# Four-layer gated cross-attention stack: order of the first scores and the second group's query product while two sixteen-head attentions fill

**Profiler page.** One profiled execution on the slowest core, in us unless ns is written; L12 is line 12 of the kernel. 1 busy time (PEld: TensorE's weight loads), 2 busy tenths in 40 slices (PEclk: granted clock), 3 DMA queues, 4 the chain that ended last, 5 costly groups with the idle time before them and its releaser, 6 DMA issues. The chain is left out here.

```text
span 838.5 us, 20816 instructions
## 1 busy us (share of the span) xinstructions
PE 708.2 (84%) x7954; PEld 488.7 (58%) x7954; DVE 565.4 (67%) x1436; ACT 408.0 (49%) x733; POOL 392.6 (47%) x884
## 2 busy tenths in 40 slices
PE   2489899998999999999798557258999999688884
PEld 1256676775666666666587214136767676476663
DVE  3688777865677766656378688436787786557673
ACT  3266677764222232221465228255767776445551
POOL 7587555753004001010563104856656746558863
PEclk9999999999999999999999658568999999979997
DMA  4645433104444224460110000153333320001011
GB/s 134 176 136 183 133 91 100 55 3 103 103 102 99 68 42 100 102 127 2 35 42 1 0 0 2 34 141 103 102 91 93 100 79 3 14 13 51 26 39 38
DMA packets 63170, 60.13 MB, mean 72 GB/s; under 512 B 4496, under 2 KB 54368, under 8 KB 62816
## 3 DMA queue, kind: packets, MB, share of 16 engines
q1 hardware_dynamic: 62352, 54.85, 25.7%
q10 hardware_dynamic: 720, 3.95, 1.3%
HBM read 31.26 MB, written 2.36 MB: 40 GB/s over the span
## 5 line engine op out<-in xcount | busy, mean ns | idle before, releaser
L82 POOL TENSOR_SCALAR n_eps_var<-n_mv 128x4 f32<-128x4 f32 (+1 forms) x30 | 11.8, 393 | 197.7 <-DVE n_mv L73 183.5
L662 ACT ACTIVATE m_silu<-ps_s 128x512 f32<-128x512 f32 x64 | 38.2, 597 | 117.4 <-PE ps_e L700 115.9
L302 DVE TENSOR_REDUCE a_rowmax<-a_ps_s 128x8 f32<-128x1024 f32 x64 | 78.2, 1222 | 21.0 <-PE a_ps_s L404 19.5
L302 DVE TENSOR_REDUCE a_rowmax<-ps_s 128x8 f32<-128x1024 f32 x64 | 78.1, 1220 | 20.7 <-PE ps_s L404 19.6
L623 DVE TENSOR_TENSOR m_prod<-m_silu,ps_e 128x512 f32<-128x512 f32 x64 | 43.8, 684 | 52.2 <-ACT m_silu L662 52.2
L344 ACT ACTIVATE a_probs<-a_ps_e 128x1024 f32<-128x1024 f32 x64 | 65.6, 1025 | 26.5 <-PE a_ps_e L422 23.1
L344 ACT ACTIVATE a_probs<-ps_e 128x1024 f32<-128x1024 f32 x64 | 65.6, 1025 | 26.3 <-PE ps_e L422 23.0
L699 PE MATMUL ps_s<-m_xs,wp 128*128 128x512 f32 x128 | 67.1, 607 | 0.0
L700 PE MATMUL ps_e<-m_xs,wp 128*128 128x512 f32 x128 | 65.9, 596 | 0.0
L275 POOL TENSOR_TENSOR a_negmax<-a_zeros,a_rowmax 128x16 bf16<-128x16 f32 x64 | 14.3, 223 | 83.2 <-DVE a_rowmax L302 83.2
L628 DVE TENSOR_TENSOR m_hid<-m_prod,a_parts_t 128x512 f32<-128x512 f32 x64 | 44.3, 693 | 7.0
(11 more groups left out here) (385 smaller groups left out, 1903.7 us busy)
## 6 DMA issues: line engine op xcount, KB each, us to landing
a_parts_t<-a_k_parts SPq DMA_DIRECT2D x96, 128.0 KB, 2.5
a_parts_t<-a_q_parts SPq DMA_DIRECT2D x96, 128.0 KB, 2.6
a_parts_t<-combine SPq DMA_DIRECT2D x16, 768.0 KB, 10.0
a_ctx_b<-ctx_t SPq DMA_DIRECT2D x16, 256.0 KB, 3.2
a_parts_t<-combine SPq DMA_DIRECT2D x16, 256.0 KB, 3.9
x<-x_in SPq DMA_DIRECT2D x8, 256.0 KB, 4.1
a_cs<-ctx_t SPq DMA_DIRECT2D x8, 256.0 KB, 2.8
t_cs<-ctx_t SPq DMA_DIRECT2D x8, 256.0 KB, 3.0
```

The source lines that it names most:

```text
L302: dve.tensor_reduce(self.rowmax[n % self.BUFS][:, :, 4 * half:4 * half + 4], self.ps_s, AX.X, ALU.max).then_inc(self.max_ready, 1)
L662: act.activation(self.silu[k % 2][:], self.ps_g[k % 2], ACT.Silu).then_inc(self.silu_ready, 1)
```

**Timings so far.**

| what | number |
|---|---|
| median of 3 runs | 843.68 us (838.99 to 843.86) |
| profiled execution, its time and span | 840.28 us, 838.5 us |
| PE, DVE, ACT, POOL busy | 84%, 67%, 49%, 47% |
| mean granted TensorE clock | 0.937 |
| scores of the first attention, L404 | from 31.0 to 181.1 us |
| scores of the second attention, L404 | from 561.4 to 704.2 us |
| one half of a batch's scores in either fill (8 matmuls) | 0.61 us |
| query parts, 128 KB DMA, median from issue to landing | 2.6 us |
| DMA share, 24 to 30 us and 30 to 36 us | 0.78 and 0.93 |

**Reference program.**

```python
x = x + jnp.tanh(g_xattn[0]) * _L0_xattn_ref(_layernorm(x), ctx, ctx, ...)   # sixteen heads
x = x + jnp.tanh(g_ffn[0]) * _L0_ffn_ref(_layernorm(x), ...)                 # sixteen experts, top 8
...
x = x + jnp.tanh(g_xattn[2]) * _L2_xattn_ref(_layernorm(x), ctx, ctx, ...)   # sixteen heads
...
# the sixteen-head attention
qh, kh, vh = proj(q, Wq, bq), proj(k, Wk, bk), proj(v, Wv, bv)
scores = jnp.einsum('bhqd,bhkd->bhqk', qh, kh) / jnp.sqrt(8)
attn = jax.nn.softmax(scores, axis=-1)
out = jnp.einsum('bhqk,bhkd->bhqd', attn, vh)
return concat(out) @ Wo.T + bo
```

**Modification.** TensorE, VectorE and GpSimd take the pieces of steps 5 and 6 in another order, in both sixteen-head attentions. On TensorE and VectorE step 5 is no longer a step of its own: step 6 is called with `q_step=5`, so that the second group's query pieces run at their places inside step 6. TensorE then goes: first half of batch 0's scores, the transposes of the second group's rows, second half of the scores, query product. VectorE goes: both halves' row maxima, then the rest of the query product. GpSimd takes step 7 (negated maxima of batch 0, two normalised rows of the third group) ahead of step 6 (the cut of the second group's queries). ScalarE and the DMA queue keep their order. In the first attention the statistics of the fourth group, the bias cast and the two gate operations on VectorE, and the bias rows on TensorE, stand behind step 6 instead of between steps 5 and 6.

```diff
-    def vector(self, dve, s):
+    def vector(self, dve, s, q_step=None):
...
-        n = self.group(s, 1)
+        n = self.group(s if q_step is None else q_step, 1)
         if n is not None:
             dve.wait_ge(self.q_high, n + 1)
             reach(dve, self.q_cut, n)
...
-    def tensor(self, pe, s):
+    def tensor(self, pe, s, q_step=None):
...
-        n = self.group(s, 1)
+        n = self.group(s if q_step is None else q_step, 1)
         if n is not None:
             pe.wait_ge(self.xn_ready, n + 1)
             pe.wait_ge(self.k_rest, n + 1)
...
-        n = self.group(s, 1)
+        n = self.group(s if q_step is None else q_step, 1)
         if n is not None:
             pe.wait_ge(self.xn_taken, n + 1)
             pe.matmul(self.flat_a, w["wq_t"], self.xn_t[:], start=True, stop=True).then_inc(self.q_made, 1)
...
                 a0.gpsimd(pool, 5)
                 norm_a.invert(pool, 2, 3)
+                a0.gpsimd(pool, 7)
                 a0.gpsimd(pool, 6)
-                a0.gpsimd(pool, 7)
...
                 loaded_stats(2)
-                a0.vector(dve, 5)
+                a0.vector(dve, 6, 5)
                 loaded_stats(3)
...
-                for s in range(6, a0.STEPS):
+                for s in range(7, a0.STEPS):
                     a0.vector(dve, s)
...
-                for s in (1, 4, 5):
+                for s in (1, 4):
                     a0.tensor(pe, s)
+                a0.tensor(pe, 6, 5)
                 pe.wait_ge(ident_made, 1)
...
                 last.then_inc(bias_rows, 1)
-                for s in range(6, a0.STEPS):
+                for s in range(7, a0.STEPS):
...
                 a.gpsimd(pool, 5)
+                a.gpsimd(pool, 7)
                 a.gpsimd(pool, 6)
-                a.gpsimd(pool, 7)
...
                 a.vector(dve, 4)
-                for s in range(5, a.STEPS):
+                a.vector(dve, 6, 5)
+                for s in range(7, a.STEPS):
                     a.vector(dve, s)
...
-                    a.tensor(pe, s)
+                    if s != 5:
+                        a.tensor(pe, s, 5 if s == 6 else None)
```

**Forecast.** Where the change acts, the fill's chain was the bound, not one engine's throughput; later steps TensorE. Gains of about 3.3 us (second attention) and 0.5 to 1.3 us (first), about 4 of 843.7, gave 839.8 us, range 835.8 to 843.8.

**After the run.** Faster: a run takes 0.77% less time than it did.

| | before | after |
|---|---|---|
| median | 840.68 us (10 runs, 838.87 to 843.86) | 834.96 us (10 runs, 832.16 to 838.68) |
| profiled execution, its time and span | 840.28 us, 838.5 us | 835.81 us, 834.0 us |
| PE, DVE, ACT, POOL busy | 84%, 67%, 49%, 47% | 85%, 68%, 49%, 47% |
| mean granted TensorE clock | 0.937 | 0.934 |
| scores of the first attention, L404 | from 31.0 to 181.1 us | from 27.5 to 181.0 us |

The ratio after to before is 0.9923, with a 95% interval of 0.9900 to 0.9946. The medians differ by 5.7 us; the interval on 840.7 us is 4.5 to 8.4 us. The first three runs of before had a median of 843.68, three microseconds above that of all ten. A ratio here is an estimate of its own and need not equal the quotient of the two medians beside it.

What follows compares the result with a forecast made beforehand.

Steps and rivals of the forecast that it cites:

- Direction and mechanism: Both fills: faster, because batch 0's two maxima move into VectorE's wait for the query product; no work added or removed.
- The baseline: Whole kernel: the old time of 843.7 us from which the forecast gain of about 4 us was taken.
- The first attention: First fill: 3.9 us go, the query product starts 2.5 to 3.3 us later; net gain 0.5 to 1.3 us.
- the landing of group 0's query parts: First fill: last issue at 25.4, landing adds 2.6 to 3.4 us, so scores start at 28 to 28.8.
- 28 to 28.8 with 0.61, 1.2 and 0.61 us: First fill: scores' start plus half scores, a maximum, half scores; query product near 31 instead of 28.37.
- The feared collision with DMAs: First fill, DMAs 0.78 to 0.93 busy: later landing of group 0's parts, with longer low clock in both fills, about 846 us.
- The second attention: Second fill: of 3.9 us between query rest and batch 1's maxima, a net gain of about 3.3 us.
- The query product was to start 0.56 us later: Second fill: the price of standing behind the second half of scores, a start near 559.9 instead of 559.34.
- The gains reached the end: Later steps, bound by TensorE: both fills' gains should reach the end, about 4 us of 843.7.
- a part lost if the clock rises no earlier: Gains on the way to the end: part is lost if the granted clock rises no earlier than now; no size given.

**Why the time fell by more than was forecast.**

**Direction and mechanism were right.** The main cause of the gain is that VectorE now does both row maxima of batch 0 while it would otherwise wait for the second group's query product. Before, 3.9 us lay between the end of the query rest and batch 1's maxima in the second attention, filled by two maxima and two halves of scores that take turns on one PSUM tile. With the new order in the second attention alone batch 1's maxima followed the rest with no gap, and the kernel took 836.47 us for 840.1 (ratio 0.9958, 0.9941 to 0.9974). With only one of the two halves moved, TensorE began its scores just as early, but 1.93 us of the 3.85 us stayed. That ties the gain in the fill to the two maxima and not to an earlier start of TensorE. At the end of the kernel the half move is not resolved (ratio 0.9988, 0.9973 to 1.0003).

**The baseline was off by 3.0 us.** The forecast, 839.8 us, was 3.9 us under a median of three runs, 843.7. Ten runs put the old kernel at 840.7, and the profiled execution, known beforehand, had taken 840.3. Taken from 840.7, the same 3.9 us would have given 836.8; measured were 835.0, below the 835.8 to 843.8 that the forecast allowed. This is the larger part of the miss of 4.8 us.

**The first attention was mis-sized: forecast 0.5 to 1.3 us, measured 1.6 to 1.9 us up to batch 1's maxima.** The step that failed is the landing of group 0's query parts, for which TensorE now waits. It was put at 2.6 to 3.4 us behind the end of their last issue (25.4), so that scores would start at 28 to 28.8. The profile counts a landing from the start of an issue, and the last issue started at 24.8. For these parts that count was 2.3 to 2.4 us, in the trace of before too, which puts the landing at 27.2 in that trace. In the changed kernel scores started at 27.49, which is 1.9 us behind the end of that issue. A second slip is in the sum: 28 to 28.8 with 0.61, 1.2 and 0.61 us gives 30.4 to 31.2 for the query product, 2.1 to 2.8 us later than before, and not "near 31" and 2.5 to 3.3. The product started at 29.95, 2.46 us behind the scores, as those three terms say; with this attention changed alone it started at 29.65. The query rest was delayed by 1.4 and 1.3 us. The feared collision with DMAs that are 0.78 to 0.93 busy did not happen.

**A stall that was not forecast took part of it back.** In the first fill the square of the gate weights on VectorE lasted 1.19 us (1.01 with the first attention changed alone) where it had lasted 0.27. Putting GpSimd's two steps back in the old order brought it to 0.27, and batch 1's maxima came 2.7 us earlier than before instead of 1.6 to 1.9. GpSimd's cut of the query parts had come to lie over that square. What delayed it was less the negated maxima, done at 32.85, than the two normalised rows of the third group that go with them: they ran from 32.84 to 34.43, while the query rest was there at 33.37. The Trainium skill, "SBUF — State Buffer", section "SBUF: two separate sides", says that a VectorE instruction with two SBUF inputs and a GpSimd instruction that reads SBUF exclude each other, and whichever starts second waits for the whole of the first. The trace agrees: GpSimd began at 35.09 and ended at 36.24, the square began at 35.19 and ended at 36.38. So nothing shows a gain from the part of the change that puts the negated maxima first on GpSimd. In the second fill TensorE comes to them only behind the value product, and they were there in time in either order. With the old GpSimd order the kernel took 832.81 us against 840.1 (ratio 0.9917, against 0.9923 with the new one). The intervals overlap, so the end-to-end price of GpSimd's new order is not resolved.

**The second attention was sized nearly right: forecast 3.3 us, measured 3.7 to 3.8 us at the same clock.** The query product was to start 0.56 us later, behind the second half of the scores. With this attention changed alone it started 1.59 us after the transposes, where it was 1.31 us before: a delay of 0.28 us. The second half of the scores started 1.19 us behind the key rest and not 1.3, and the product followed 0.54 us behind their start and not 0.7.

**Both together account for the result.** Changed one at a time, and with a query product of 2.07 and 2.08 us, the first fill was 1.9 us shorter and the second 3.7 us, together 5.6 us; the medians differ by 5.7 with both changed. By the ratios the attentions gave 0.43% and 0.42% one at a time, together 0.85%, and both at once 0.77% (0.54% to 1.00%). The share of the first is known less well at the end than in its fill: alone it gave 1.8 to 5.4 us.

**The gains reached the end, as forecast, but single traces show it only for the second fill.** From the third group's key product of the second attention to the end it was 265.5 us before and 265.1 us after. Between the fills the traces scatter by more than the first one's gain: the second attention began at 540.6 us in the changed kernel and at 536.9 and 535.2 in the two others with the new order in the first attention, and at 538.3 to 539.8 in the four with the old order. That the first gain arrives rests on the times: with the first attention changed alone the kernel took 837.53 us for 840.1 (ratio 0.9957, 0.9936 to 0.9978). The forecast also allowed for a part lost if the clock rises no earlier. That was seen with the second attention changed alone: the third group's key product took 2.07 us for 1.13, and of 4.3 us won up to it 3.4 were left behind it.

**The clock was not the cause.** In the changed kernel's trace the query product of the second fill had the full clock and took 1.13 us for 2.08, which made that fill 4.8 us shorter up to batch 1's maxima: about 1.1 us of this trace's gain in this fill came with the clock. Two other kernels with the same order on TensorE and VectorE there had the low clock, 2.08 and 2.07 us, and gained 3.7 and 3.8 us. Filler matmuls put into TensorE's idle time of the second fill, in the old order, did not raise the clock and gained nothing (ratio 1.0, 0.9984 to 1.0015); what a high clock would be worth there they do not show. In the middle of the kernel, where no code had changed, the trace after had a clock of 0.57 between 96 and 100 us and that of before 1.00; with the first attention changed alone it was 1.00 too, and with the first attention untouched and the second changed 0.71. The Trainium skill, "TensorE: Matmul & The Clock Gate", section "What's actually happening", says that the number of slow matmuls at a start differs from run to run of one kernel. No kernel was profiled twice here. What fits is that four kernels with the same old order in the first attention differed in its third key product: 1.13 and 1.12 us in two of them and 2.07 us in the other two. Whether the new order makes a high clock likelier stays open.

**What to carry to other kernels.**

When two engines take turns on one buffer while a pipeline fills, look for a long wait of one of them nearby and put whole turns into it; count what the moved piece must itself wait for, and a landing from the start of its issue if that is how the profile counts it. Take the baseline from all known executions, the profiled one too, before a forecast of half a per cent. When VectorE's or GpSimd's order moves, check which operations newly lie over each other: a 0.27 us operation became 1.19 us here.

**What was not expected of the hardware.**

- VectorE's product of two SBUF operands of 16 by 128 (L1502) took 0.27 us in the five traces in which it began 0.09 us before the recorded end of a GpSimd operation (L265, 1.15 us), and 1.19 and 1.01 us in the two in which it began 0.10 and 0.28 us behind the start of that operation. In those two it ended 0.14 us behind the operation's end. The wait shows as a longer instruction and not as idle time.
- With the old order and bf16 matmuls of 128 by 128 added in TensorE's idle time of the second fill, 35 of them from 557 us on, the clock did not rise. It was 0.50 from 560 us to 570 us, with TensorE busy for 3.79 of 5 us and then 4.66 of 5 us.
- With the new order in the second attention alone, whole or only its first half, the third key product of that fill took 2.07 and 2.08 us, where it took 1.13 before. The old order has such products too: in the first attention, untouched in both kernels, it took 2.07 us in one of them and 1.12 in the other.
- In the first fill the query product took 2.07 us before while the granted clock of that stretch, 24 to 30 us, reads 1.00. Row and duration disagree there, so of the clock of this fill only the durations are used here.
